# Group norm and depthwise convolution on eight cores: the taps' bands loaded in two transfers of 16 and 4 rows

## The chip, the cores and the metric

The kernel runs on the 8 cores of one Trainium2 chip. Each core works alone on 48 of the 384 channels. The metric is the device time of the slowest core, in microseconds (us); lower is better.

## What is computed

```python
x: (32, 384, 56, 56) fp32
def reference(x, w77, b77, w53, b53, w35, b35, w7w, w7h, w5w, w5h):
    v = group_norm(x, G=32, eps=1e-5)        # 12 channels share a mean and a variance per image
    bias = (b77 + b53 + b35)[None, :, None, None]
    conv = (dwconv(v, w77, 3, 3) + dwconv(v, w53, 2, 1) + dwconv(v, w35, 1, 2)
            + dwconv(dwconv(v, w7w, 0, 3), w7h, 3, 0)
            + dwconv(dwconv(v, w5w, 0, 2), w5h, 2, 0) + bias)
    return x + conv
```

All five branches are one 7x7 depthwise convolution of the normalised input, whose zero padding sits outside the normalised image.

## The kernel before

**Tiles.** A core has 4 groups g of 12 channels, numbered n = 12g + i. The partitions are 32 images times 4 quarters of an image (14 rows each, with 3 halo rows above and below: IR = 20 rows). A channel's quarter is cut into 9 tiles of 6 columns plus 2 columns at the side. A tile (20 rows x 6 columns = 120 values) is normalised on ScalarE and GpSimd (`z`), transposed on TensorE (line 953, into `tps`), split in a high and a low fp16 half (`xT` on ScalarE, `xL` on VectorE) and then multiplied on TensorE by a banded matrix of the channel's taps, `band` (lines 986 and 997, into `cps`); the two side columns go through `rband` (line 990). VectorE adds one half of the result to `xin` (line 843), ScalarE and GpSimd the other (lines 667 and 584).

**The bands.** `band` and `rband` hold the taps of CHUNK = 4 channels in each of NCH = 3 places k. Row r of an input tile reaches output rows r-6 to r, so for one row most of the 14 output rows are zeros. The strips in DRAM (`taps_strip`, `rest_strip`, `bias_strip`) are written once at the start, and a band is read from them by one access pattern that moves by one record line per row. The first group writes all 20 x 14 rows of the band in one transfer, zeros too. Later groups write over the same place, and they load four pieces of 5 rows; each piece brings only the output rows that its input rows can reach (5, 10, 10 and 5 of 14), since the rest is zero already. Then come the bias (2 partitions) and `rband`. All of a chunk's transfers count on one semaphore, `band_loaded[k]`.

**The order of the work.** The Sync engine (SP) issues nearly all transfers, in program order. In the setup it loads group 0, then alternates: the rest of the bands of group 0 and the input of groups 1 and 2 (line 385). In the loop, `steps(g)` does for each k: wait until chunk k's convolutions are done (`half_done[0]`); load band, bias and rest of group g+1 into place k (lines 340, 355, 361); wait for `sum_done`; store chunk k in four transfers (line 369); load the input of the chunk that lies 8 chunks ahead in four transfers (line 385). TensorE runs, for each channel, the transposes of the channel two ahead and then the convolution. Ahead of the first channel of each chunk it waits for `band_loaded`, that is, for every band, bias and rest transfer of the chunk. VectorE takes the statistics of the next group (line 781) between its other work; they wait for that input (`x_loaded`).

Of the kernel before, what the change touches and what calls it, by code (L numbers as in the profile page):

```python
# [4 lines left out]
def bass_groupnorm_dwconv_kernel(nc: bass.Bass, x, weights, out):  # L5
# [11 lines left out]
    ROWS = H // Q  # L17
# [4 lines left out]
    IR = ROWS + 2 * PAD  # L22
# [13 lines left out]
    KB = KP + 2  # L36
    CONST_AT = 96

    BAND_ROWS = 5

    N_BAND_FIRST, N_BAND = 3, IR // BAND_ROWS + 2

    NT_ACT = 6
    OW = TW + 2 * PAD
# [1 line left out]
    CHUNK = 4  # L46
# [66 lines left out]
    with ctx:  # L113
# [3 lines left out]
        def sem(name):  # L117
            return ctx.enter_context(nc.semaphore(name))
# [82 lines left out]
        band_loaded = [sem(f"band_loaded{k}") for k in range(NCH)]  # L201
# [46 lines left out]
        def last_group(g):  # L248
            return g == GROUPS - 1

        def later(g, i, d):

            g2, i2 = g + (i + d) // CG, (i + d) % CG
            return g2, i2, g2 < GROUPS
# [6 lines left out]
        var_eps, newton, r0, rough_shift = [tmp[:, j:j + 1] for j in range(4)]  # L261
# [75 lines left out]
        def load_rows(eng, g, k, r0, r1, o0, o1):  # L337

            dst = band[r0 * TW:r1 * TW, k, o0:o1, :, :, :].rearrange("p r c a w -> p (r c a w)")
            eng.dma_start(dst, bass.AP(taps_strip.tensor, (g * NCH + k) * RECORD + (r0 + o0) * LINE,  # L340
                                      [[LINE, r1 - r0], [1, TW], [1, (o1 - o0) * LINE]])).then_inc(band_loaded[k], 16)

        def load_band(eng, g, k):

            if g == 0:
                load_rows(eng, g, k, 0, IR, 0, ROWS)
            else:
                for r0 in range(0, IR, BAND_ROWS):
                    r1 = r0 + BAND_ROWS
                    load_rows(eng, g, k, r0, r1, max(0, IR - TAPS + 1 - r1), min(ROWS, IR - r0))  # L350

        def load_bias(eng, g, k):
# [24 lines left out]
        def _(sp):  # L377
# [15 lines left out]
            def load_bands(k):  # L393

                load_band(sp, 0, k)
                load_bias(sp, 0, k)
                load_rest(sp, 0, k)
# [19 lines left out]
            def steps(g):  # L417
                for k in range(NCH):
                    if not last_group(g):
                        wait(sp, half_done[0], g * CG + (k + 1) * CHUNK)  # L420
                        load_band(sp, g + 1, k)
                        load_bias(sp, g + 1, k)
                        load_rest(sp, g + 1, k)

                    if last_group(g) and k == NCH - 1:
                        for i in range(k * CHUNK, CG - 1):
                            sp.wait_ge(sum_done, g * CG + i + 1)
                            store_channel(sp, g, i)
                        continue
                    wait(sp, sum_done, g * CG + (k + 1) * CHUNK)  # L430
                    store(sp, g, k)

                    ahead = k + AHEAD
                    g2, k2 = g + ahead // NCH, ahead % NCH
                    if g2 < GROUPS:

                        before = g if k else g - 1
                        wait(sp, x_stored[(k - 1) % NCH], (before + 1) * (16 * Q))
                        load(g2, g2 % XRING, k2)
# [498 lines left out]
        def _(pe):  # L938
# [16 lines left out]
            def transpose(g, i):  # L955

                for t in range(NT + 1):
                    transpose_tile(g, i, t)
# [44 lines left out]
            def share_triples(g, start):  # L1003

                pe.wait_ge(spread_ready, g + 1)
                nc.tensor.matmul(qps, same[:, :], spread[:, :, :].rearrange("p q v -> p (q v)"),
                                 start=start, stop=True, skip_group_check=True).then_inc(quad_ready, 1)
# [41 lines left out]
            def steps(g):  # L1049
                for i in range(CG):  # L1050
                    g2, i2, there = later(g, i, 2)
                    ahead = there and g * CG + i > 1
                    if ahead:
                        transpose(g2, i2)
                    if i % CHUNK == 0:
                        pe.wait_ge(band_loaded[i // CHUNK], (N_BAND_FIRST + g * N_BAND) * 16)
                    convolve(g, i)
                    if i == SCALE_AT and not last_group(g):
                        share_triples(g + 1, False)
                    if there and not ahead:  # L1060
                        transpose(g2, i2)

            for g in range(GROUPS):
                steps(g)
# [32 lines left out]
```

## Time and profile before

| | |
|---|---|
| median of 3 runs | 194.01 us (192.06 to 194.3) |
| the profiled execution | 194.15 us |
| its slowest core, first to last instruction (core 7) | 192.4 us |
| spans of the 8 cores | 188.1 to 192.4 us |
| TensorE matmul busy (core 7) | 164.5 us, 86% |
| VectorE, ScalarE, GpSimd busy | 152.4, 144.5, 131.8 us |
| moved by DMA (core 7) | 47.63 MB, mean 248 GB/s |

The page describes one execution on the slowest core. An engine's busy time is the sum of its instructions; "idle before" is the time for which an engine stood still ahead of an instruction, put down to what released it. "SPq" is SP's queue of DMA issues: its durations are the time that SP took to hand a transfer over, not the transfer itself. "PEclk" is the share of full clock that TensorE was granted; 1.00 is 2.4 GHz and 0.50 is 1.2 GHz.

### The profile page before, as it was taken

What the parts mean: (1) busy time and instruction counts of PE and PEld (TensorE: products, weight loads), DVE (VectorE), ACT (ScalarE), POOL (GpSimd) and SP (SyncE); (2) the same over time, 40 slices, a digit from 0 to 9 for tenths busy, and PEclk for the clock granted to TensorE, in tenths of its full rate; (3) what the DMA queues carried; (4) which work ended last, traced back from release to release, by engine and by line L of the source; (5) the groups of instructions that cost most, each with busy time, mean ns of one, the idle gap of its engine ahead of it and who ended that gap; (6) DMA issues with size and microseconds to landing.
All of it is one profiled execution on the core that took longest, in us unless ns stands there. A gap on an engine that the chain in (4) does not pass through costs nothing.

```text
span 192.4 us, 5072 instructions; the slowest of 8 cores (188.1 to 192.4 us)
## 1 busy us (share of the span) xinstructions
PE 164.5 (86%) x1938; PEld 154.6 (80%) x1938; DVE 152.4 (79%) x267; ACT 144.5 (75%) x185; POOL 131.8 (69%) x174
## 2 busy tenths in 40 slices
PE   0098978799876899999979939999998999999991
PEld 0033867699765799999979939999988999999991
DVE  5689666987998999999889973799986575765752
ACT  7452289798872799998977953989987989899630
POOL 7997059484445889687768972686767988866440
PEclk9999999999999999999999996999999999999999
DMA  5999959999999999998999989575917119080385
GB/s 149 229 313 333 213 153 287 305 290 309 352 290 332 333 306 311 301 225 318 249 234 374 246 239 360 213 292 180 343 46 296 76 37 355 5 323 16 136 324 211
DMA packets 17445, 47.63 MB, mean 248 GB/s; under 512 B 2168, under 2 KB 4701, under 8 KB 17422
## 3 DMA queue, kind: packets, MB, share of 16 engines
q1 hardware_dynamic: 17166, 46.69, 76.6%
q10 hardware_dynamic: 256, 0.63, 0.9%
q8 instruction: 15, 0.25, 0.5%
q14 instruction: 8, 0.07, 0.1%
HBM read 27.84 MB, written 19.47 MB: 246 GB/s over the span
## 4 chain that ended last, share of the span: by engine, by line
PE 43%; DMA 22%; SPq 16%; DVE 14%; issue 3%; POOL 1%; DVEq 0%
PE cps L986 19%; PE tps L953 13%; PE cps L997 9%; DMA rband<-rest_strip 8%; DMA xin<-in_x_dram 7%; DMA chan_dram<-chcol 7%; DVE bns L781 5%; DVE xL L835 5%; SPq L390 4%; SPq L385 4%; SPq L340 3%; DVE xin L843 2%; SPq L369 2%; SPq L355 1%; PE cps L990 1%
## 5 line engine op out<-in xcount | busy, mean ns | idle before, releaser
L986 PE MATMUL cps<-band,xT 122*128 122x168 f16 (+1 forms) x864 | 76.8, 233 | 6.3 <-DMA rband<-rest_strip 4.1
L584 POOL TENSOR_TENSOR xin<-xin,y 128x490 f32<-128x490 f32 x47 | 53.5, 1138 | 29.6 <-DVE xin L843 29.5
L652 ACT ACTIVATE xT<-tps 120x1280 f16<-120x1280 f32 x47 | 58.1, 1237 | 17.8 <-PE tps L950 17.8
L986 PEld LDWEIGHTS cps<-band,xT 122*128 122x128 f16 x864 | 62.8, 97 | 7.9 <-DMA rband<-rest_strip 4.5
L835 DVE TENSOR_TENSOR xL<-tps,xT 120x1152 f16<-120x1152 f32 x47 | 63.3, 1348 | 1.8 <-ACT xT L652 1.8
L953 PE MATMUL tps<-ident,z 128*120 128x128 f32 x432 | 56.0, 276 | 3.9 <-DVE xL L835 2.6
L953 PEld LDWEIGHTS tps<-ident,z 128*120 128x120 f32 x432 | 47.8, 140 | 4.8 <-issue 2.5
L843 DVE SCALAR_TENSOR_TENSOR xin<-cps,chan,xin 128x378 f32<-128x378 f32 (+1 forms) x49 | 29.7, 607 | 23.4 <-PE cps L997 23.0
L644 ACT ACTIVATE z<-xin,norm 128x720 f32<-128x720 f32 x48 | 47.5, 992 | 0.1
L997 PE MATMUL cps<-band,xL 122*128 122x168 f16 (+1 forms) x432 | 46.2, 233 | 0.0
L781 DVE BATCH_NORM_STATS2 bns<-xin 128x6 f32<-128x448 f32 x63 | 36.1, 609 | 1.0 <-DMA xin<-in_x_dram 1.0
L667 ACT ACTIVATE y<-cps,chan 128x490 f32<-128x490 f32 x47 | 31.2, 665 | 5.7 <-PE cps L997 5.7
L997 PEld LDWEIGHTS cps<-band,xL 122*128 122x128 f16 x432 | 32.4, 97 | 0.1
L526 POOL TENSOR_SCALAR z<-xin,norm 128x360 f32<-128x360 f32 x48 | 30.9, 643 | 1.7 <-ACT xin L715 1.7
L509 POOL TENSOR_SCALAR xin<-xin,inside,norm 128x672 f32<-128x672 f32 (+1 forms) x22 | 19.2, 878 | 0.3
L1024 PE MATMUL tps<-xin,neighbour 128*128 128x504 f32 x16 | 10.3, 780 | 10.1 <-DMA xin<-in_x_dram 10.1
L1024 PEld LDWEIGHTS tps<-xin,neighbour 128*128 128x128 f32 x16 | 3.6, 248 | 15.3 <-issue 15.3
L790 DVE BATCH_NORM_STATS2 bns<-xin 128x6 f32<-128x392 f32 x24 | 12.5, 554 | 2.7 <-DMA xin<-in_x_dram 2.5
L541 POOL TENSOR_TENSOR zr<-zf,zr 128x160 f16<-128x160 f32 x12 | 5.9, 491 | 12.1 <-ACT zr L659 12.1
L950 PE MATMUL tps<-ident,zr 128*120 128x128 f16 x48 | 10.5, 222 | 1.3 <-POOL zr L541 1.3
L990 PE MATMUL cps<-rband,xT 120*128 120x112 f16 x48 | 10.2, 213 | 0.0
L547 POOL TENSOR_TENSOR norm<-outside,mv 128x2 f32<-128x2 f32 x4 | 0.8, 195 | 10.8 <-DVE mv L812 10.8
(82 smaller groups left out, 91.0 us busy)
## 6 DMA issues: line engine op xcount, KB each, us to landing
out_dram<-xin SPq DMA_DIRECT2D x47, 392.0 KB, 4.3
xin<-in_x_dram SPq DMA_DIRECT2D x18, 560.0 KB, 10.8
xin<-in_x_dram SPq DMA_DIRECT2D x18, 476.0 KB, 12.9
xin<-in_x_dram SPq DMA_DIRECT2D x12, 392.0 KB, 9.2
rband<-rest_strip SPq DMA_DIRECT2D x12, 105.0 KB
band<-taps_strip SPq DMA_DIRECT2D x18, 56.2 KB
band<-taps_strip SPq DMA_DIRECT2D x3, 315.0 KB
band<-taps_strip SPq DMA_DIRECT2D x18, 28.1 KB
```

What stands on the lines that cost most here:

```text
L509: return nc.gpsimd.tensor_scalar(rows, rows, inside[:, side:side + 1], norm[:, g % XRING, 2 + side:3 + side], ALU.mult, ALU.add)
L526: nc.gpsimd.tensor_scalar(z_tiles(n, NT_ACT, NT), x_tiles(g % XRING, i, NT_ACT, NT), norm[:, g % XRING, 0:1], norm[:, g % XRING, 1:2], ALU ...
L584: nc.gpsimd.tensor_tensor(xs, xs, y[:, i % 2, :].rearrange("p (r w) -> p r w", w=WIDTHS[1]), ALU.add).then_inc(sum_done, 1)
L644: nc.scalar.activation(z_tiles(n, 0, NT_ACT), x_tiles(g % XRING, i, 0, NT_ACT), ACT.Identity, bias=norm[:, g % XRING, 1:2], scale=norm[:, ...
L652: nc.scalar.activation(xT[0:KP, i % 3, :], tps[0:KP, i % 2, 0:(NT + 1) * P], ACT.Copy).then_inc(hi_ready, 1)
L667: nc.scalar.activation(y[:, i % 2, :].rearrange("p (r w) -> p r w", w=WIDTHS[1]), c_half(1), ACT.Identity, scale=chan[:, n:n + 1]).then_in ...
L781: taken = nc.vector.bn_stats(bns[:, s, :], xin[:, g % XRING, k * CHUNK:(k + 1) * CHUNK, at:at + STAT])
L835: nc.vector.tensor_tensor(xL[0:KP, i % 3, :], tps[0:KP, i % 2, 0:NT * P], xT[0:KP, i % 3, 0:NT * P], ALU.subtract).then_inc(lo_ready, 1)
L843: nc.vector.scalar_tensor_tensor(out=xs, in0=c_half(h), scalar=chan[:, n:n + 1], in1=xs, op0=ALU.mult, op1=ALU.add).then_inc(half_added, 1)
L953: return nc.tensor.transpose(tps[0:KP, i % 2, t * P:(t + 1) * P], z[:, i % 2, t * KP:(t + 1) * KP], ident[:, :])
L986: nc.tensor.matmul(dst[:, :, col:col + cols], xT[0:KB, i % 3, t * P:(t + 1) * P], mats[part][:, :, off:off + cols], start=(t, part) == (sp ...
L997: last = nc.tensor.matmul(dst[:, :, col:col + cols], xL[0:KB, i % 3, t * P:(t + 1) * P], mats[0][:, :, off:off + cols], start=False, stop= ...
```

## The change

The cuts of a band move from rows 0, 5, 10, 15, 20 (later groups) and 0, 20 (first group) to rows 0, 16, 20 in every group. The rule for which output rows a piece brings stays as it is. With the new cuts rows 0 to 15 reach all 14 output rows, and rows 16 to 19 reach the last 4. The number of transfers on `band_loaded` is now 4 in every group (two of the band, bias, rest), which the wait on TensorE follows. Nothing that is computed changes.

```diff
--- before.py
+++ after.py
@@ -36,9 +36,9 @@
     KB = KP + 2
     CONST_AT = 96
 
-    BAND_ROWS = 5
-
-    N_BAND_FIRST, N_BAND = 3, IR // BAND_ROWS + 2
+
+    BAND_CUTS = (0, 16, IR)
+    N_BAND = 4
 
     NT_ACT = 6
     OW = TW + 2 * PAD
@@ -342,11 +342,10 @@
 
         def load_band(eng, g, k):
 
-            if g == 0:
-                load_rows(eng, g, k, 0, IR, 0, ROWS)
-            else:
-                for r0 in range(0, IR, BAND_ROWS):
-                    r1 = r0 + BAND_ROWS
+            for r0, r1 in zip(BAND_CUTS, BAND_CUTS[1:]):
+                if g == 0:
+                    load_rows(eng, g, k, r0, r1, 0, ROWS)
+                else:
                     load_rows(eng, g, k, r0, r1, max(0, IR - TAPS + 1 - r1), min(ROWS, IR - r0))
 
         def load_bias(eng, g, k):
@@ -1053,7 +1052,7 @@
                     if ahead:
                         transpose(g2, i2)
                     if i % CHUNK == 0:
-                        pe.wait_ge(band_loaded[i // CHUNK], (N_BAND_FIRST + g * N_BAND) * 16)
+                        pe.wait_ge(band_loaded[i // CHUNK], (g + 1) * N_BAND * 16)
                     convolve(g, i)
                     if i == SCALE_AT and not last_group(g):
                         share_triples(g + 1, False)
```

SP's issues in the setup, before: the band of the first chunk of group 0 and of the second, each as one transfer of 120 partitions, between the loads of group 1's input.

```order
L385 DMA xin<-in_x_dram 32x4x1120
L340 DMA band<-taps_strip 120x1x1344
L355 DMA band<-bias_strip 2x1344
L361 DMA rband<-rest_strip 120x448
L408 DMA chan<-chan_dram 128x48
L385 DMA xin<-in_x_dram 32x4x1120
L385 DMA xin<-in_x_dram 32x4x952
```

The same place of the changed kernel.

```order
L384 DMA xin<-in_x_dram 32x4x1120
L340 DMA band<-taps_strip 96x1x1344
L340 DMA band<-taps_strip 24x1x1344
L354 DMA band<-bias_strip 2x1344
L360 DMA rband<-rest_strip 120x448
L407 DMA chan<-chan_dram 128x48
L384 DMA xin<-in_x_dram 32x4x1120
L384 DMA xin<-in_x_dram 32x4x952
```

Each band of the first group is now two issues, of 96 and of 24 partitions and with the same number of elements in each, and what follows on SP stands one issue further back per band. The lines of the file below `load_band` move up by one, as line 385 to 384.

SP's issues for one chunk of a later group, before, from its band to the first load of input behind it.

```order
L340 DMA band<-taps_strip 30x1x480
L340 DMA band<-taps_strip 30x1x960 x2
L340 DMA band<-taps_strip 30x1x480
L355 DMA band<-bias_strip 2x1344
L361 DMA rband<-rest_strip 120x448
L369 DMA out_dram<-xin 32x4x784 x4
L385 DMA xin<-in_x_dram 32x4x952
```

The same place of the changed kernel.

```order
L340 DMA band<-taps_strip 96x1x1344
L340 DMA band<-taps_strip 24x1x384
L354 DMA band<-bias_strip 2x1344
L360 DMA rband<-rest_strip 120x448
L368 DMA out_dram<-xin 32x4x784 x4
L384 DMA xin<-in_x_dram 32x4x952
```

Four issues have become two. The 96 partitions take 1344 elements each, where the four pieces took 480 or 960; the 24 take 384.

## Rows read from the trace of the kernel before

**Rows 1.** Page, slices of 4.81 us: granted TensorE clock, DMA busy, in tenths

```profile
PEclk9999999999999999999999996999999999999999
DMA  5999959999999999998999989575917119080385
```

**Rows 2.** Spans of single cores, with the mean granted TensorE clock

```profile
core 2: 192.3 us, clock 0.995
...
core 6: 191.5 us, clock 0.981
core 7: 192.4 us, clock 0.991
```

**Rows 3.** Waits, core 7: who waited for whom, us, times, longest

```profile
PE cps L986 <- DMA rband<-rest_strip: 4.1, 2, 3.3
```

**Rows 4.** The same view of core 2

```profile
PE cps L986 <- DMA rband<-rest_strip: 2.7, 1, 2.7
```

**Rows 5.** The same view of core 6

```profile
DVE bns L781 <- DMA xin<-in_x_dram: 2.8, 2, 1.7
```

**Rows 6.** Timeline of PE, core 7: start, us, what, [idle <-releaser]

```profile
106.35 0.87 PE L986 MATMUL cps<-band,xT 122*128 122x168 f16 x10
...
109.34 0.87 PE L986 MATMUL cps<-band,xT 122*128 122x168 f16 x10
...
115.79 0.88 PE L986 MATMUL cps<-band,xT 122*128 122x168 f16 x10 [3.30 <-DMA rband<-rest_strip]
```

**Rows 7.** Windows, core 7: us, busy by engine, PEclk, DMA share, GB/s

```profile
24.00:29.00 5.00, 3.67 (x48) 3.53 (x46) 3.11 (x9) 4.32 (x8) 2.80 (x5) 1.00 0.60 157
60.00:85.00 25.00, 23.68 (x297) 23.51 (x298) 24.19 (x42) 20.65 (x25) 20.48 (x26) 1.00 0.99 303
117.20:120.60 3.40, 3.40 (x23) 3.40 (x22) 2.08 (x3) 1.51 (x3) 1.14 (x1) 0.50 0.97 364
```

**Rows 8.** Timeline of SP's DMA issues, core 7: start us, us, what

```profile
22.38 0.90 SPq L340 DMA_DIRECT2D band<-taps_strip  x1
...
26.71 0.80 SPq L340 DMA_DIRECT2D band<-taps_strip  x1
...
28.86 6.46 SPq L385 DMA_DIRECT2D xin<-in_x_dram  x4
...
77.76 6.04 SPq L340 DMA_DIRECT2D band<-taps_strip  x4
83.84 2.83 SPq L355 DMA_DIRECT2D band<-bias_strip  x1
...
95.12 4.26 SPq L340 DMA_DIRECT2D band<-taps_strip  x4
...
100.82 0.39 SPq L361 DMA_DIRECT2D rband<-rest_strip  x1
```

**Rows 9.** Issues into band, core 7: count: ns min/median/max, first and last

```profile
L340 SPq DMA_DIRECT2D band<-taps_strip x39: 692/738/3261, 22.4 to 156.5; - x39
L355 SPq DMA_DIRECT2D band<-bias_strip x12: 491/510/2827, 23.3 to 157.2; - x12
```

**Rows 10.** DMA view: queue with packets, MB, share of 16 engines; issues, KB each

```profile
q1 hardware_dynamic: 17166, 46.69, 76.6%
...
band<-taps_strip SPq DMA_DIRECT2D x18, 56.2 KB
band<-taps_strip SPq DMA_DIRECT2D x3, 315.0 KB
band<-taps_strip SPq DMA_DIRECT2D x18, 28.1 KB
```

**Rows 11.** Chain that ended last, core 7: start us, us, what

```profile
32.38 13.99 DMA xin<-in_x_dram
...
100.82 14.92 DMA rband<-rest_strip
...
120.50 0.80 PE cps L986 x10
```

## The prediction

> **What bounds the kernel now.** I read four views in this order: spans by core, waits, the timelines of TensorE and SP, and the chain.
>
> The spans say that there is no single bound. Cores 2, 6 and 7 end at 191.5 to 192.4 us, while the least of the eight is at 188.1 by the table above [rows 2]. The profiled execution took 194.15 us and its slowest core 192.4, so 1.75 us lie around the span. Its 194.15 is 0.14 above the median of the runs shown, 194.01, so I use the two as one. The three runs spread over 2.2 us.
>
> The waits say why cores 7 and 2 are late. Ahead of its first convolution of a chunk, TensorE waited for the chunk's loads: 3.3 us at the longest on core 7 and 2.7 on core 2 [rows 3, 4]. Core 6 has no such wait. Its VectorE stood 2.8 us for input during the statistics [rows 5], so it entered the steady part late.
>
> The timeline of TensorE puts core 7's wait at the first chunk of group 2. A channel takes 109.34 - 106.35 = 2.99 us, a chunk 11.96. The convolution due at 112.5 starts at 115.79. The next one starts at 120.50, which is 4.71 us later and not 2.99, because the clock fell to 0.50 (1.2 GHz) from 117.2 to 120.6, behind the idle 3.3 us [rows 6, 7, 11]. So the wait cost core 7 3.3 + 1.7 = 5.0 us.
>
> SP's timeline says what is late. Four band issues take 3.0 us when nothing blocks them (4 x 0.738), but 6.04 from 77.76 and 4.26 from 95.12. A bias of 2 partitions, usually 0.51, took 2.83 [rows 8, 9]. The DMA engines are full in this part (share 0.99 from 60 to 85 at 303 GB/s), and SP is held by full queues. The awaited chunk's last load is issued at 100.82 and takes 14.9 us to land [rows 7, 8, 11]. Beyond slice 28 of 40 the DMA rows fall to 1 to 7 tenths, and no load is awaited there [rows 1].
>
> **The change part by part.**
>
> 1. *Two issues fewer per chunk of groups 1 to 3.* 2 x 0.74 = 1.5 us of SP time each [rows 9]. The awaited chunk is the fourth such chunk in SP's order, so 4 x 1.5 = 6.0 us less issue work lies ahead of its last load.
>
> 2. *One issue more per band of group 0.* The trace has no 96- or 24-partition issue. The bounds are 0.69 (the least of the pieces) and 0.90 (the 120-partition band) [rows 8, 9]. I take the median 0.74, as the issue is mostly independent of size. Three such bands give 2.2 us more, and leave 6.0 - 2.2 = 3.8 us.
>
> 3. *More bytes in the later groups.* Before, a band moved 2 x 28.1 + 2 x 56.2 = 168.6 KB. Now rows 0 to 15 bring 16 x 14 and rows 16 to 19 bring 4 x 4 of the 280 cells that are 315 KB: 240 / 280 x 315 = 270 KB. That is 101 KB more per chunk, 0.9 MB in all. At 303 GB/s it is 0.34 us per chunk, 1.4 us over four [rows 7, 10]. Group 0 moves the same bytes. In the last two groups the engines have room, and this costs nothing there; without that room it would be the same 0.34 us a chunk.
>
> 4. *What is left of the wait.* 3.8 - 1.4 = 2.4 us earlier. The bounds are 0 (SP only stands longer at full queues, and the landing does not move) and 3.3 (the wait is gone). I take 2.4: core 7 keeps 0.9 us and core 2 keeps 0.3. With 0.9 us idle I expect no fall of the clock, so core 7 gains 1.7 more. If it falls still, core 7 keeps that.
>
> 5. *The start.* On SP the band of chunk 0 (22.38) and that of chunk 1 (26.71) stand ahead of the input load whose last issue lands 14 us after 32.38, and VectorE's statistics start on that load [rows 8, 11]. Two extra issues put it back by at most 1.5 us, and by nothing if the DMA engines are what it waits for. Between 24 and 29 their share is 0.60, so they are partly starved of issues; but from 28.86 four loads take 6.46 us where 4 x 0.74 would be 3.0, so most of a delay is taken up by the blocked time behind [rows 7, 8]. I take 0.5 us, on every core.
>
> The sum by cores: core 7: 192.4 - 2.4 - 1.7 + 0.5 = 188.8. Core 2: 192.3 - 2.4 + 0.5 = 190.4. Core 6: 191.5 + 0.5 = 192.0, for it had no such wait. With 1.75 us around it, core 6 gives 193.75. Its late input is partly chance of that execution; without it, core 2 would give 192.15. I take the middle, **193.0 us**: the stall goes, but the slowest core becomes another one.
>
> Why the bias issue blocks for 2.83 us, though it carries 5.2 KB, the trace leaves to inference: the queues of a few DMA engines must be fuller than the rest. The Trainium skill ("DMA: Bandwidth & Descriptors", section "Why a DMA increments its semaphore by 16 and not by 1") says that a transfer runs on the largest number up to 16 that divides both patterns' slowest sizes. By that rule a 5-row piece runs on 5 engines, always the lowest, the bias on 2, and the new transfers on 16 and on 4. No row here shows engines apart. By the rule the fullest engine's share of a band falls from 168.6 / 5 = 33.7 KB to 252 / 16 + 18 / 4 = 20.3 KB. An engine moves 46.69 MB / (16 x 0.766 x 192.4 us) = 19.8 KB/us [rows 2, 10], so it gains 0.68 us a chunk, 2.7 us over four, in place of my 2.4. For group 0 the rule gives 10 engines before, and the lowest four now carry the same 12 rows each, so the start gains nothing.
>
> **The rivals.**
>
> - *The landing does not move (0.25).* SP's saved time is spent standing at full queues, and the added bytes cancel the rest. For it: SP is blocked for much of 63 to 121 us. Against it: the blocked issues are above all the band's and the bias's own [rows 8]. Core 7 then stays at 192.4 + 0.5, and the time is 194.6 us.
> - *Slower by the start (0.15).* The two extra issues pass in full into the load at 32.38 and so into VectorE's chain. Price 1.5 us on every core, core 6 among them: 191.5 + 1.5 + 1.75 = 194.8. It decides as soon as the shift passes 192.4 - 191.5 = 0.9 us, since core 6 gets nothing back. For it: the DMA share of 0.60. Against: the blocked issues behind.
> - *Core 6's lateness is not lasting (0.20).* The waits go altogether, and the slowest core ends near 189. The time is 189 + 0.5 + 1.75 = 191.2 us. For it: core 7 alone would be at 188.8, and the runs' lowest is 192.06. Against: with eight cores one is usually late.
> - *My forecast (0.40).*
>
> **How the numbers follow.** The forecast's own range is 192.1 to 193.8. The cases spread from 191.2 to 194.8, and the runs by about 1 us to either side; 191.2 to 195.2 leaves 2 in 10 outside. A measurement here can tell about 2% (3.9 us) from no change. Faster than 190.1 needs the third rival and a lucky start: 0.06. Slower than 197.9 needs more than any price above: 0.03. Within: 0.91.
>
> **What would show it.** In the changed profile: band issues with a median near 0.74 us, 24 of them (2 x 12); no bias issue over about 1 us; TensorE's wait for `rband` at group 2's first chunk under 1.5 us, and PEclk free of a dip behind it; DMA bytes 47.63 + 0.9 MB; VectorE's first wait for input in the statistics at most 0.5 us later. It is wrong if that wait stays near 3 us (step 4), if input lands over 1 us later on all cores (step 5), or if the landing of later loads slips by more than 0.34 us a chunk (step 3).

## The result, and the profile after

| | before | after |
|---|---|---|
| median, measured together (20 runs each) | 194.09 us | 194.88 us |
| the profiled execution | 194.15 us | 193.78 us |
| slowest core's span in it | 192.4 us (core 7) | 192.0 us (core 5) |

The ratio is 1.0076 [1.0042, 1.011]: the changed kernel was slower by 0.8%, less than the 2% of a verdict, but beyond the interval of this measurement. I had forecast 193.0 us, 0.5% faster. Three repeats, told below, gave 1.0022, 0.9924 and 0.9977, so the four lie around 1.000; a change of half a per cent either way is not settled by them. Ratios leave out the executions in which a die ran slow and those more than 1.5% above the fastest of their kernel; the medians in this text keep them. What is to be explained is why the issue time saved on SP brought next to nothing.

Spans of the cores of the changed kernel, as for [rows 2]:

```profile
core 0: 189.4 us, clock 0.979
core 1: 190.0 us, clock 0.988
core 2: 187.3 us, clock 1.000
core 3: 190.8 us, clock 0.991
...
core 5: 192.0 us, clock 0.978
core 6: 188.5 us, clock 0.988
core 7: 189.2 us, clock 0.991
```

Cores 2, 6 and 7, which ended last before, end between 187.3 and 189.2. Core 5 has taken their place. The waits of core 5 (who waited for whom, us, times, longest), as for [rows 3]:

```profile
PE tps L1023 <- DMA xin<-in_x_dram: 12.0, 3, 9.6
...
PE cps L985 <- DMA rband<-rest_strip: 2.5, 1, 2.5
```

It is the wait that cores 7 and 2 had [rows 3, 4]. Core 3 has 2.4 us of it, core 7 1.3, core 2 0.6 and core 1 0.2. That is 7.0 us over the eight cores, where it was 9.8 before (4.1 on core 7, 3.0 on core 5, 2.7 on core 2). Core 5 thus had this wait before, too, and ended at 189.9 us all the same. Of the 7.0 us only 2.7 lie at the first chunk of group 2 (2.5 on core 5, 0.2 on core 3), where before it was 9.0. The other 4.4 lie one chunk later, between 124 and 128 us, where before no core waited.

TensorE's timeline on core 5 (start, us, what, idle before it and its releaser), as for [rows 6]:

```profile
106.99 0.87 PE L985 MATMUL cps<-band,xT 122*128 122x168 f16 x10
...
109.98 0.87 PE L985 MATMUL cps<-band,xT 122*128 122x168 f16 x10
...
115.61 1.54 PE L985 MATMUL cps<-band,xT 122*128 122x168 f16 x10 [2.48 <-DMA rband<-rest_strip]
...
120.07 0.87 PE L985 MATMUL cps<-band,xT 122*128 122x168 f16 x10
```

On core 5 the stall is at the same place, the first chunk of group 2. The channel behind it starts 4.46 us later and not 2.99, so the clock takes another 1.47 us. The same view of core 7 of the kernel before has its next channel at 120.30, 4.51 us after the stall, so it was 1.52 there. Core 7 of the changed kernel starts that chunk without a wait, at 112.86, and stands at the next one:

```profile
112.86 0.88 PE L985 MATMUL cps<-band,xT 122*128 122x168 f16 x10
...
126.29 0.88 PE L985 MATMUL cps<-band,xT 122*128 122x168 f16 x10 [1.30 <-DMA rband<-rest_strip]
```

The windows of core 5 (us, busy by engine, PEclk, DMA share, GB/s), as for [rows 7]:

```profile
24.00:29.00 5.00, 3.67 (x53) 3.53 (x53) 2.56 (x10) 4.49 (x8) 2.08 (x4) 1.00 0.68 197
60.00:85.00 25.00, 24.50 (x287) 24.50 (x288) 23.77 (x41) 20.12 (x25) 19.81 (x25) 0.93 1.00 292
85.00:112.00 27.00, 25.94 (x329) 25.55 (x327) 25.62 (x45) 23.69 (x30) 21.34 (x28) 1.00 0.99 271
112.00:117.00 5.00, 2.52 (x23) 2.33 (x21) 2.75 (x6) 2.10 (x2) 2.83 (x4) 0.83 1.01 323
117.00:124.00 7.00, 7.00 (x82) 7.00 (x80) 4.71 (x6) 5.28 (x7) 3.20 (x4) 0.88 0.98 311
```

SP's DMA issues on core 5 (start, us it took, what), as for [rows 8]:

```profile
87.06 6.07 SPq L384 DMA_DIRECT2D xin<-in_x_dram  x4
93.17 1.57 SPq L340 DMA_DIRECT2D band<-taps_strip  x2
...
95.32 0.34 SPq L360 DMA_DIRECT2D rband<-rest_strip  x1
...
102.33 6.51 SPq L384 DMA_DIRECT2D xin<-in_x_dram  x4
108.89 1.56 SPq L340 DMA_DIRECT2D band<-taps_strip  x2
...
111.02 1.66 SPq L360 DMA_DIRECT2D rband<-rest_strip  x1
```

The issues into `band` on core 5, as for [rows 9]:

```profile
L340 SPq DMA_DIRECT2D band<-taps_strip x24: 607/686/2740, 22.4 to 154.4; - x24
L354 SPq DMA_DIRECT2D band<-bias_strip x12: 223/486/875, 23.9 to 155.2; - x12
```

The bias issues of core 6, in the same view:

```profile
L354 SPq DMA_DIRECT2D band<-bias_strip x12: 339/444/2987, 22.6 to 151.7; - x12
```

The chain that ended last on core 5, as for [rows 11]:

```profile
95.32 20.24 DMA rband<-rest_strip
115.61 1.54 PE cps L985 x10
```

The same load on core 5 of the kernel before, from SP's timeline, TensorE's timeline and the chain:

```profile
99.46 0.39 SPq L361 DMA_DIRECT2D rband<-rest_strip  x1
...
115.02 0.88 PE L986 MATMUL cps<-band,xT 122*128 122x168 f16 x10 [3.03 <-DMA rband<-rest_strip]
...
99.46 15.51 DMA rband<-rest_strip
```

Here is the heart of the case, and it has to be read on one core at a time. On core 5 SP hands over the awaited load at 95.32 instead of 99.46, 4.1 us earlier, but it takes 20.24 us instead of 15.51 and lands at 115.56, where before it landed at 114.97. Nothing was won there. On core 7 it is handed over at 94.46 instead of 100.82. TensorE uses it without a wait at 112.86, so it landed at least 2.9 us earlier than before (100.82 + 14.92 = 115.74). On core 2 (94.45 instead of 101.71) the chunk starts without a wait at 111.61, so the load landed at least 5.5 us earlier than before (117.11).

Over the eight cores the awaited load is handed over 3.7 us earlier on average (94.5 instead of 98.2). The four loads of input behind the bands take back part of what the band issues save. At about 87 and 102 us they took 6.07 and 6.51 us on core 5 (4.8 and 5.1 as a mean of the cores), where in the kernel before they took 3.1 and 3.2 as a mean. The bias issues are not unblocked either: the longest is 0.88 us on core 5, but 2.5 to 3.0 on cores 1, 3, 4 and 6.

The page's slices and the line of the queue, as for [rows 1] and [rows 10]:

```profile
PEclk9999999999998899999999996999999999999998
...
DMA  5999978999999999999999999999857156080385
...
q1 hardware_dynamic: 17196, 47.62, 81.0%
```

Slices 8 to 28 are all nines; in the kernel before the row swings from slice 26 on [rows 1]. From 115 to 130 us the share, as a mean of the cores, is 0.97 where it was 0.78. The queue's packets took 0.810 x 192.0 = 155.5 us of the 16 engines' time, and 0.766 x 192.4 = 147.4 before. As means of the eight cores it is 154.3 and 146.8, 5.1% more time for 2.0% more bytes.

### The profile page after: what moved, and what is told of

Read it like the earlier page. It is cut to its first block, busy times and chain, and to the rows that moved or that the text cites. A ratio compares the mean times of both kernels' runs of the same rounds, so it can differ in the third digit from the quotient of the medians.

```text
span 192.0 us, 5057 instructions; the slowest of 8 cores (187.1 to 192.0 us)
## 1 busy us (share of the span) xinstructions
PE 164.5 (86%) x1938; PEld 155.7 (81%) x1938; DVE 152.7 (80%) x267; ACT 144.5 (75%) x185; POOL 131.9 (69%) x174
## 3 DMA queue, kind: packets, MB, share of 16 engines
q1 hardware_dynamic: 17196, 47.62, 81.0%
## 4 chain that ended last, share of the span: by engine, by line
PE 40%; DMA 26%; DVE 12%; SPq 9%; POOL 5%; issue 4%; ACT 1%; POOLq 0%; ACTq 0%; DVEq 0%
PE cps L985 18%; PE tps L952 11%; DMA rband<-rest_strip 11%; DMA out_dram<-xin 9%; PE cps L996 8%; DMA xin<-in_x_dram 7%; DVE bns L780 4%; DVE xL L834 4%; SPq L389 4%; SPq L384 3%; DVE xin L842 2%; SPq L368 1%; POOL xin L508 1%; POOL z L525 1%; POOL xin L583 1%
## 5 line engine op out<-in xcount | busy, mean ns | idle before, releaser
L985 PE MATMUL cps<-band,xT 122*128 122x168 f16 (+1 forms) x864 | 78.0, 236 | 4.3 <-DMA rband<-rest_strip 2.5
L985 PEld LDWEIGHTS cps<-band,xT 122*128 122x128 f16 x864 | 64.2, 98 | 5.5 <-DMA rband<-rest_strip 2.7
L1023 PE MATMUL tps<-xin,neighbour 128*128 128x504 f32 x16 | 9.4, 716 | 12.1 <-DMA xin<-in_x_dram 12.0
L1023 PEld LDWEIGHTS tps<-xin,neighbour 128*128 128x128 f32 x16 | 3.2, 222 | 16.8 <-issue 16.8
```

What stands on the lines that cost most here:

```text
L985: nc.tensor.matmul(dst[:, :, col:col + cols], xT[0:KB, i % 3, t * P:(t + 1) * P], mats[part][:, :, off:off + cols], start=(t, part) == (sp ...
```

## The experiments

A ratio is to the kernel before on the same chip in the same session. The first three sessions fell on different chips, so only what is in one session is compared closely.

**First session (kernel before: 193.85 us): the two halves of the change, and the bytes.**

`first_one` leaves the first group's band in one transfer and cuts only the later ones.

```diff
-            for r0, r1 in zip(BAND_CUTS, BAND_CUTS[1:]):
-                if g == 0:
-                    load_rows(eng, g, k, r0, r1, 0, ROWS)
-                else:
+            if g == 0:
+                load_rows(eng, g, k, 0, IR, 0, ROWS)
+            else:
+                for r0, r1 in zip(BAND_CUTS, BAND_CUTS[1:]):
```

> The first group's band in one transfer of 20 rows as before, the later groups in 16 and 4 rows as in the change. Theory BYTES (the 101 KB more per later chunk pass through DMA engines that are full until about 120 us): the loss stays, ratio to the kernel before 1.008, DMA share of q1 near 81%. Theory START (the extra issues of group 0 put the first loads back): the loss goes, ratio 1.000 or under. Theory SPREAD (the later bands now stand on every DMA engine, whatever their bytes): 1.008.

Measured: 1.0027 [0.9982, 1.0073]. Two issues fewer in the later chunks gain nothing by themselves, with the bytes that they bring.

`first_two` is the other half: the first group cut at row 16, the later ones still in four pieces.

```diff
-            for r0, r1 in zip(BAND_CUTS, BAND_CUTS[1:]):
+            for r0, r1 in zip(*((BAND_CUTS, BAND_CUTS[1:]) if g == 0 else ((0, 5, 10, 15), (5, 10, 15, 20)))):
```

> The complement: the first group's band in 16 and 4 rows, the later groups in four pieces of 5 rows as before. BYTES and SPREAD: ratio 1.000. START: ratio 1.008, and VectorE's first wait for input longer by up to 1.5 us.

Measured: 1.0106 [1.0021, 1.0192], from four runs. The waits for `rband` were 4.5 us on core 7, 3.0 on core 1, 2.8 on core 3 and 0.2 on core 4. Windows from 85 to 100 us of core 2, then of core 3 (columns as above):

```profile
85.00:100.00 15.00, 14.87 (x191) 14.66 (x188) 14.22 (x23) 13.77 (x17) 11.21 (x14) 1.00 1.01 306
```

```profile
85.00:100.00 15.00, 14.87 (x190) 14.66 (x188) 14.24 (x23) 13.78 (x17) 11.21 (x14) 1.00 0.93 263
```

The engines do the same work in both, but core 3 moves 263 GB/s to core 2's 306. The other pairs go the same way: 265, 278 and 264 on cores 1, 5 and 7, and 343, 291 and 354 on cores 0, 4 and 6. So the cut of the first group alone is a loss, and nearly all of the wait for `rband` is on odd cores, which move fewer bytes in this stretch.

`rows_8` is the change with fewer bytes: the transfer of 16 rows brings output rows 0 to 7 only, 8 x 16 cells instead of 14 x 16. It leaves out taps of output rows 8 to 13 in the later groups. 96 of 280 cells of 315 KB are 108 KB less per chunk; the issues stay as they are.

```diff
+                elif r0 == 0:
+                    load_rows(eng, g, k, r0, r1, 0, 8)
```

> The change, but in later groups the 16-row transfer brings only output rows 0 to 7 (the other taps of these rows stay those of an earlier group, so this part of the band is left out): 144 of 280 cells, 162 KB per band, a little less than the 168.6 KB before. Issues and DMA engines are those of the change. BYTES: ratio 1.000 or under, since two issues fewer remain. START: 1.008. SPREAD: about 1.006.

Measured: 0.9888 [0.9812, 0.9963]. Beside `first_two`, with the same cut of the first group and about the same bytes (168.6 and 162 KB a band), it is 0.9888 / 1.0106 = 0.978, intervals disjoint. Two things differ from the change at once, though: the bytes, and the length of a row in the large transfer (1536 B, for 8 of 14 output rows, instead of 2688).

`cuts_10` cuts the later bands at row 10, with the first group in one. Each of its two transfers brings 10 of 14 output rows, 225 KB a band, 45 KB less than the change.

```diff
-    BAND_CUTS = (0, 16, IR)
+    BAND_CUTS = (0, 10, IR)
```

> First group in one transfer as before, later groups in two transfers of 10 rows each, 10 of 14 output rows: 200 cells, 225 KB per band (56 KB more than before, 45 KB less than the change), two issues. BYTES: ratio about 1.004. START: 1.000. SPREAD: between 1.000 and 1.006, as fewer DMA engines take part.

Measured: 1.0046 [0.9985, 1.0107], from four runs, not to be told from `first_one` although it moves 45 KB less per chunk.

**Second session (kernel before: 195.86 us): issues, and the order on SP.**

`four_issues` moves the same bytes to the same places as the change, but each later transfer is cut in two along the output rows. It issues four again, and no piece is of 5 rows.

```diff
-                    load_rows(eng, g, k, r0, r1, max(0, IR - TAPS + 1 - r1), min(ROWS, IR - r0))
+                    o1 = min(ROWS, IR - r0)
+                    load_rows(eng, g, k, r0, r1, 0, o1 // 2)
+                    load_rows(eng, g, k, r0, r1, o1 // 2, o1)
```

> The change, but in later groups each of the two transfers is cut in two along the output rows: four issues as before, the bytes (270 KB) and the DMA engines of the change. Theory FULL QUEUES (SP stands at full queues anyway, so its issue time is worth nothing): the same as the change, ratio to before 1.007 to 1.010. Theory ISSUE TIME (what the change gained came from two issues fewer, 1.5 us a chunk): clearly slower than the change, 1.015 or more, with band landings later by 1 us a chunk.

Measured: 0.9868 [0.9794, 0.9942]. The two issues per chunk that the change saves are back, and the kernel is faster than before by 1.3%.

`rows_8_one` is `rows_8` with the first group in one transfer; it leaves out the same taps.

> As rows_8 (in later groups rows 0 to 15 bring only output rows 0 to 7, so a part of the taps is left out), and the first group's band in one transfer again. With no band waits left, it shows the first group's cut alone. Theory START COSTS (the extra issues delay the first loads): faster than rows_8, ratio to before under 0.985. Theory START HELPS (the cut evens the DMA engines, the input of group 1 lands 2 to 3 us earlier): slower than rows_8, ratio 0.992 to 0.998.

Measured: 0.9974 [0.9933, 1.0015]. With the first group in one transfer, the saved bytes, the two issues saved and the larger pieces together gain 0.3%, within the interval, where `rows_8` gained 1.1% and, repeated below, 1.4%. These ran on different chips. If the difference is not the chips', most of the gain needs the first group's cut.

`defer_16_4` keeps the change and moves the input loads of a step behind the band, bias and rest of the next step on SP, so that the awaited loads are issued ahead of that input.

```diff
                         load_rest(sp, g + 1, k)
+                    if g * NCH + k > 0:
+                        load_ahead(*((g, k - 1) if k else (g - 1, NCH - 1)))
```

> The change, and each load of input in the loop is issued one step later on SP, behind the next chunk's band, bias and rest. Theory QUEUED BEHIND INPUT (the bands are late because 2 MB of input that is needed much later stand ahead of them in full queues): TensorE's waits for rband go, ratio about 0.990. Theory TOTAL BYTES (whatever the order, the DMA engines are the bound until 120 us): ratio stays at 1.00 or above, with new waits for input on VectorE in group 2.

Measured: 0.9883 [0.9842, 0.9925]. No core waited for `rband`. VectorE waited instead, for input: 4.4 us in the statistics of core 2, from its waits:

```profile
DVE bns L783 <- DMA xin<-in_x_dram: 4.4, 2, 2.4
```

`defer_5` has the same order with the pieces of before.

> The kernel before with the same later issue of the input loads. QUEUED BEHIND INPUT: ratio about 0.990, no wait for rband. TOTAL BYTES: 1.00.

Measured: 1.0114 [1.0052, 1.0177]. The same reordering loses with 5-row pieces. From the waits of core 6:

```profile
DVE bns L784 <- DMA xin<-in_x_dram: 7.3, 4, 3.2
...
PE cps L989 <- DVE xin L846: 6.3, 4, 4.2
```

The pair tells more than either alone: under one order, the change beats the pieces of before by 0.9883 / 1.0114 = 0.977, intervals disjoint, although it moves more bytes. So it does carry a gain somewhere, and in SP's old order most of it is not seen. The pair doesn't say whether the gain is in the first group's cut or in the later bands, for both differ.

**Third session (kernel before: 194.59 us): the change again, beside its neighbours.**

> The change itself, beside the kernel before and its relatives on one chip, since the chips of the earlier studies differed (kernel before 193.85 and 195.86 us). Theory BYTES: the change is not faster than before, ratio 1.000 to 1.010. Theory CHIP: the ratio depends on the chip, and on one where the kernel before is slow it comes out under 0.995.

> four_issues again (the change's bytes and DMA engines in four issues). It was 1.3% faster than before on one chip, where the change had not been run. Theory PACING (more, smaller transfers are better than two large ones): faster than the change by 1% or more on the same chip. Theory CHIP: the same as the change within 0.5%.

> first_one again: the first group's band in one transfer, later groups 16 and 4 rows. Theory START HELPS: slower than the change by 0.5% or more on the same chip, input of group 1 landing 2 to 3 us later. Theory START COSTS: faster than the change by 0.5%.

> rows_8 again (in later groups rows 0 to 15 bring only output rows 0 to 7, so a part of the taps is left out). Theory BYTES: faster than the change by 1.0 to 2.0% on the same chip, with no wait of TensorE for rband on any core.

| kernel | ratio | interval |
|---|---|---|
| `change_2` (the change) | 1.0022 | [0.9974, 1.007] |
| `four_issues_2` | 0.9939 | [0.9887, 0.999] |
| `first_one_2` | 1.0009 | [0.9954, 1.0064] |
| `rows_8_2` | 0.9861 | [0.9808, 0.9914] |

`rows_8_2` against `change_2` is 0.9861 / 1.0022 = 0.984, 3.1 us for 108 KB less in each of 9 later chunks, which come in shorter rows as well (1536 B instead of 2688). Three of the eight spans of `rows_8_2`, among them the least and the greatest:

```profile
core 1: 186.5 us, clock 0.994
core 2: 187.4 us, clock 0.989
...
core 7: 187.9 us, clock 0.989
```

All eight lie within 1.4 us, and TensorE waits for `rband` on one core only, 0.8 us. Fewer bytes do not quicken a core so much as they take the late core away.

`first_one_2` against `change_2` is the start. VectorE waits there for input at the statistics of the full tiles (line 780). Over the cores `first_one_2` has 7.2 us of this wait (1.9, 0.3, 2.1, 0.4, 2.1, 0.2, 0.2) where `change_2` has 0.8, on core 2. Yet `change_2` waits for `rband` on five cores, core 6 the longest:

```profile
PE cps L985 <- DMA rband<-rest_strip: 3.3, 2, 1.8
```

and `first_one_2` on one, for 0.6 us. The two times agree. It looks as if the cut of the first group lets VectorE through earlier and the core then stands at the band it reaches too soon. That reading rests on one profile of each; in the profiles of `change_3` and `change_4` only two cores wait for `rband`, 2.6 and 2.0 us in all.

**Fourth session (kernel before: 193.96 us): is it SP's pace?**

`pad_issues` keeps the change and issues the bias three times per later chunk, to three pairs of partitions. That gives back the two issues, with 10 KB, and cuts no row.

```diff
-                        load_bias(sp, g + 1, k)
+                        for at in (0, 2, 4):
+                            load_bias(sp, g + 1, k, at)
```

> The change, and two idle copies of the 5.2 KB bias load into unused partitions of the band for each later chunk: four issues ahead of the rest load as in four_issues, but the band itself still in rows of 2688 bytes. Theory PACING BY SP (four issues keep the queues a little emptier, so that bands and cores of a pair wait less): as four_issues, 0.6 to 1.0% faster than the change on this chip. Theory ROW SIZE (what helps in four_issues is that a partition's row comes in two halves): the same as the change, or slower by up to 0.3%.

`four_later` and `two_later` are `four_issues` and the change with one load of input moved: that of the last step of the first group goes behind the band of the next.

```diff
+                    if (g, k) == (1, 0):
+                        load_ahead(0, NCH - 1)
```

> four_issues, and the input load of the group 3 chunk that stood ahead of group 2's first band is issued behind that band. Theory QUEUED BEHIND INPUT: TensorE's waits for rband at the first chunk of group 2 go on all cores, ratio to before 0.985 to 0.990, a little better than four_issues. Against it: the second chunk's band is now the late one, ratio as four_issues (0.990).

> The change with the same one input load moved behind group 2's first band. QUEUED BEHIND INPUT: faster than the change by 0.5 to 1.0%, ratio to before 0.992 to 1.000. TOTAL BYTES: as the change, the wait moves to the second chunk.

> The change again, as the measure for the three others on this chip. Over two studies it was at 1.0076 and 1.0022 of the kernel before; expected 1.000 to 1.010.

| kernel | ratio | interval |
|---|---|---|
| `change_3` (the change) | 0.9924 | [0.9882, 0.9967] |
| `pad_issues` | 0.9967 | [0.9916, 1.0019] |
| `four_later` | 0.9952 | [0.9906, 0.9999] |
| `two_later` | 0.9942 | [0.9901, 0.9982] |

No two of them differ beyond their intervals. By these ratios two issues more per chunk cost 0.4%, and the intervals allow for nothing or for about 1%. They gained nothing, so a slower SP is not what makes `four_issues` fast. One load moved gained nothing that can be told either.

**Fifth session (kernel before: 193.34 us): the version that beats both.**

> The change once more, head to head with four_issues on one chip. Its ratio to the kernel before was 1.0076, 1.0022 and 0.9924 in three studies; expected between 0.992 and 1.008, that is, not told apart from the kernel before in the mean of the studies.

> four_issues once more. Theory FOUR IS BETTER (it was 0.8% ahead of the change on the one chip where both ran): again 0.5% or more ahead. Theory NO DIFFERENCE (pad_issues gave no gain either): within 0.4% of the change.

Measured: `change_4` 0.9977 [0.9936, 1.0019], `four_issues_3` 0.9854 [0.9811, 0.9897], 190.55 us. In both sessions where it ran beside the change it was ahead, 0.9939 to 1.0022 (intervals overlap a little) and 0.9854 to 0.9977 (disjoint). In all three sessions it was ahead of the kernel before. Two spans of `four_issues_3`, the least and the greatest, TensorE's wait on core 4, and the line of the queue:

```profile
core 0: 187.7 us, clock 1.000
...
core 5: 188.7 us, clock 0.982
```

```profile
125.36 0.88 PE L987 MATMUL cps<-band,xT 122*128 122x168 f16 x10 [1.23 <-DMA rband<-rest_strip]
...
q1 hardware_dynamic: 18456, 47.62, 81.9%
```

All eight cores end within 1.0 us of each other. TensorE's waits for `rband` are there, on seven cores, of 0.5 to 1.2 us each, and all of them at the second chunk of group 2, between 124 and 126 us. At the first chunk, three profiles of `four_issues` show one wait in 24 cores, of 0.4 us; four profiles of the change show eleven in 32, of up to 2.5 us. `pad_issues` has no wait at the first chunk either, and gained no time by that.

The queue's packets take more time than in the change for the same 47.62 MB: 158.2 us as a mean of the cores of `four_issues_3`, to 153.0 in `change_4`. `rows_8_2` needs 150.7 for 46.63 MB, and the kernel before 146.8 for 46.69. So the time of the packets does not say which kernel is faster.

What makes `four_issues` better was not settled. The shorter rows (1344 B instead of 2688 B in the large transfer) remain as a cause, and were tried only together with the two issues. They are also a rival to the bytes: the two kernels that gained most in SP's old order, `rows_8` and `four_issues`, are those with the short rows, and only one of them moves fewer bytes than the change. (The kernel before has short rows too, 960 and 1920 B, in its 5-row pieces.) A kernel with the change's bytes in two issues of short rows, or with fewer bytes in long ones, was not run.

## Why the prediction missed

**The time and the sign.** 193.0 was forecast and 194.88 measured, within the range of 191.2 to 195.2 and within 2%, but on the other side of no change. The rival that the landing does not move, with 0.25 and 194.6 us, comes near the number. Its mechanism holds on core 5 alone. With the repeats the change stands at 1.000, and the fourth session's 0.9924 is nearer to the forecast's 0.995 than to 1.0076. In the three sessions that repeat the change, the mean core was 0.4, 0.8 and 0.5 us faster than before, and the slowest 0.2, 1.0 and 0.4.

**Step 1, two issues fewer, and step 2, one issue more per first-group band.** The size held: 24 band issues with a median of 0.69 us, and the awaited load handed over 3.7 us earlier as a mean of the cores, where the two steps gave 3.8. The sign "no bias issue over about 1 us" failed on five cores (1.2 to 3.0 us). `four_issues` and `pad_issues` put the issues back. The first is faster than the change, the second cannot be told from it.

**Step 3, the added bytes: costed too low, and the place wrong.** I had 0.34 us per chunk up to the awaited one and none behind it, "the engines have room". I had read the DMA rows beyond slice 28 as 1 to 7 tenths; they swing between 0 and 9 [rows 1]. In the changed kernel the share from 115 to 130 us rose from 0.78 to 0.97, and four cores now wait for `rband` at the second chunk of group 2, 4.4 us in all. The best bound on the price is `rows_8_2`: 108 KB less per chunk, near to the 101 KB that the change adds, and 3.1 us faster than the change, where my sum was 1.4. Its rows are shorter too, so not all of the 3.1 need be bytes, and `four_issues` carries the same bytes as the change without that loss.

**Step 4, what is left of the wait: failed.** "3.8 - 1.4 = 2.4 us earlier" was to leave 0.9 us of wait on core 7, 0.3 on core 2, no fall of the clock, and a faster slowest core. On cores 7 and 2 the stall at group 2's first chunk went away altogether. What failed is that the relief would reach every core that can be the slowest. I had named the wait on cores 7 and 2 only; core 5 had 3.0 us of it before and 2.5 after. There the load was handed over 4.1 us earlier and flew 4.7 us longer, and the clock dropped behind the wait (0.83 and 0.88 in the windows above). In the other three profiles of the change five, two and two cores wait at this chunk, for 1.9, 1.9 and 1.2 us at the longest. Over the eleven cores that wait there in the four profiles, the load is handed over 5.9 us earlier than on the three that waited before, and TensorE starts 2.0 us earlier (at 114.0 instead of 116.0). So about a third of the earlier issue came through; the rest went into a longer flight, with a DMA share of 0.99 [rows 7]. Why some cores get all of it and core 5 none is not shown.

The prediction's 1.7 us for the clock is 1.5 by the timeline. It also took the clock on core 7 as the measure. From 60 to 65 us core 5 of the changed kernel was granted 0.66, 1.7 us of full clock, which core 7 had been spared. The last section has those rows.

**Step 5, the start: wrong sign.** The first group's cut did not put VectorE's input back by 0.5 us. VectorE's waits at the statistics of the full tiles fell from 11.2 us over the cores (1.7, 1.0, 3.1, 1.6, 2.8, 1.0) to 1.7 (core 6 1.4, core 3 0.3). That it is the cut's own work is borne out by `first_one` and `first_one_2`, which keep 6.4 and 7.2 us of it, and `first_two` with 3.0. The wait in the setup (PE at L1023) is the same: 11.0 us before and 11.1 after as a mean of the cores, though 11.0 and 12.0 on core 5.

The rule of the Trainium skill that I cited ("DMA: Bandwidth & Descriptors", section "Why a DMA increments its semaphore by 16 and not by 1") points this way too: 16 rows run on 16 engines where one transfer of 20 runs on 10. No row shows the engines apart, so this is an argument and not a finding. For the later bands it gave 2.7 us. It agrees in sign with `rows_8` against `first_two` (0.978), and in size with `rows_8_2` against the kernel before (0.0139 x 194.59 = 2.7 us, with 46.63 MB to 46.69 but without 5-row pieces). `rows_8_one`, which drops the 5-row pieces as well, gained only 0.3%. By the rule the bias runs on the two lowest engines. Its longest issue fell on three cores and rose on four (to 2.5 to 3.0 us), so its issues give the rule no support.

**How it adds up.** From the kernel before to `rows_8_2` the 5-row pieces go, the first group is cut and the bytes stay: 1.4% faster (and 1.1% in `rows_8` on another chip). From there to the change the bytes come, in longer rows: 1.6% slower. Two parts of some 3 us with opposite sign leave nothing, which is what four measurements around 1.000 say. What each part is made of is not shown. The first can be the pieces, the first group's cut, or both together, as `first_two` loses 1.1% by the cut alone and `rows_8_one` gains 0.3% without it. The second can be bytes or row length.

**The slowest core.** "With eight cores one is usually late" held. Cores 7, 2 and 6 recovered, and core 5 took their place. The rival in which no core is late (191.2 us) is what the profiles of `rows_8_2` and `four_issues_3` show, by fewer or by otherwise divided transfers, and those ran at 190.62 and 190.55 us.

## What to carry to other kernels

Where the DMA share reads 0.99 or 1.00, do not carry an issue's saved time straight to the landing: here 5.9 us of earlier issue gave 2.0 us on the cores that wait. Follow one load on the same core before and after, on every core, and look for the wait to come back one chunk later. How a transfer is divided can matter as much as its bytes, so vary one at a time. And a per cent on eight cores is a matter of the one late core, so repeat on another chip before believing its sign.

## What the hardware did that I had not expected

- The same kernel gave 1.0076, 1.0022, 0.9924 and 0.9977 against the same kernel before. The first and the third interval, [1.0042, 1.011] and [0.9882, 0.9967], do not touch. An interval from one session does not cover the difference between sessions.
- Odd cores were slower than even ones, which the kernel before does not show. Over the 13 runs behind the ratio of the first measurement, the mean span was 190.1 us on cores 1, 3, 5 and 7 and 188.5 on the others; in the repeats the gap was 0.5, 0.5 and 0.3 us. In the kernel before the odd ones were level or up to 0.3 us ahead. The gap goes with the cut of the first group. Every kernel with it has 0.3 us or more, and `first_two`, which has only that, the most, 2.4 us; `first_one`, `first_one_2` and `rows_8_one`, without it, lie between 0.3 us ahead and 0.1 behind. (`cuts_10`, also without it, has 0.6 us in four runs.) Why the cut does that is not shown.
- TensorE's clock dropped on some cores and not on others at the same place, in both kernels. From 60 to 65 us the granted clock was 0.66 on core 5 of the changed kernel and 1.00 on core 7 of the kernel before, behind 2.63 and 2.52 us of work in the 5.00 us ahead. It is not the change's doing: in the kernel before, cores 0, 1, 3, 4 and 6 were granted 0.50 to 0.68 in that stretch, and in the changed one every core but core 2 0.66 to 0.76. So [rows 1], which are core 7's, hide a dip that most cores have. The rows of core 5 of the changed kernel, and then those of cores 7 and 3 of the one before:

```profile
55.00:60.00 5.00, 2.63 (x34) 2.23 (x31) 4.96 (x10) 2.68 (x3) 1.78 (x2) 1.00 0.97 321
60.00:65.00 5.00, 4.50 (x35) 4.50 (x36) 4.26 (x13) 1.67 (x3) 3.44 (x5) 0.66 1.00 323
```

```profile
55.00:60.00 5.00, 2.52 (x33) 2.12 (x30) 4.96 (x10) 2.68 (x3) 1.77 (x2) 1.00 1.02 301
60.00:65.00 5.00, 3.68 (x43) 3.51 (x44) 4.35 (x13) 2.88 (x4) 3.65 (x5) 1.00 1.02 377
```

```profile
55.00:60.00 5.00, 2.15 (x29) 1.75 (x26) 4.88 (x10) 2.68 (x3) 1.77 (x2) 0.96 1.00 316
60.00:65.00 5.00, 4.98 (x31) 4.99 (x32) 4.19 (x11) 1.55 (x3) 3.79 (x6) 0.50 0.98 337
```
